# Second and third log-sum-exp layer: four of 49 gathered columns made by one-hot products on TensorE

**Profile.** The page is one execution under the profiler, slowest core; times in us unless marked ns, Lnnn a source line. Parts: engine busy times, 40 slices in busy tenths (PEclk is TensorE's granted clock), DMA queues, the critical chain, the costliest instruction groups (busy, mean ns, idle before and its releaser), DMA issues. The chain is left out here.

```text
span 18533.8 us, 219518 instructions
## 1 busy us (share of the span) xinstructions
PE 13216.7 (71%) x67614; PEld 8389.1 (45%) x67998; DVE 12423.4 (67%) x36095; ACT 2239.6 (12%) x3882; POOL 13108.6 (71%) x13911
## 2 busy tenths in 40 slices
PE   4555434443545449996898898894899689977997
PEld 2323312222222225554777777773455445544554
DVE  5777655665666656665788788885666566655666
ACT  2222222222223210001000000001000000000000
POOL 5777567775777747774777777774777577757776
PEclk6555555555555568887999999996888788877887
DMA  2333333332333322224999999993222222222222
GB/s 84 123 117 114 112 91 127 115 127 84 117 130 118 128 75 68 68 68 120 237 241 234 246 238 236 246 239 85 65 73 70 52 67 69 69 59 62 69 70 66
DMA packets 780802, 2214.20 MB, mean 119 GB/s; under 512 B 328971, under 2 KB 341933, under 8 KB 728029
## 3 DMA queue, kind: packets, MB, share of 16 engines
q1 hardware_dynamic: 202668, 1030.18, 16.7%
q0 software_dynamic: 437184, 506.22, 13.9%
q10 hardware_dynamic: 140336, 670.41, 13.6%
HBM read 1338.12 MB, written 867.64 MB: 119 GB/s over the span
## 5 line engine op out<-in xcount | busy, mean ns | idle before, releaser
L692 POOL DMA_INDIRECT got<-table,index x6024 | 5762.4, 957 | 1816.3 <-issue 1815.5
L652 PE MATMUL banks<-hot,parts 128*128 128x512 bf16 x18816 | 4447.1, 398 | 537.9 <-DVE kept_half L679 497.2
L692 POOL DMA_INDIRECT got<-table_a,index x3960 | 3750.1, 947 | 1191.8 <-issue 1190.9
L1488 PE MATMUL banks<-c_w,zt 64*128 64x256 f32 x28224 | 3356.4, 390 | 95.3 <-DVE logit L1546 51.3
L652 PEld LDWEIGHTS banks<-hot,parts 128*128 128x128 bf16 x19200 | 1973.5, 103 | 3000.0 <-DVE kept_half L679 560.1
L765 PE MATMUL banks<-ea,w 64*128 64x256 f32 (+1 forms) x1600 | 945.5, 692 | 2896.0 <-ACT hid L881 2845.3
L1488 PEld LDWEIGHTS banks<-c_w,zt 64*128 64x128 f32 x28224 | 2738.9, 192 | 519.7 <-DVE logit L1546 98.5
L574 DVE COPY index<-src_i 128x49 int32 x224 | 48.6, 217 | 3181.4 <-DMA got<-table,index 2231.3
L765 PEld LDWEIGHTS banks<-ea,w 64*128 64x128 f32 x1600 | 393.6, 305 | 3404.0 <-ACT hid L881 2973.5
L692 POOL DMA_INDIRECT xg<-table,index x1568 | 1486.0, 948 | 542.9 <-issue 477.6
L692 POOL DMA_INDIRECT qg<-table_q,index x1568 | 1489.5, 950 | 477.9 <-issue 466.6
(11 more groups left out here) (363 smaller groups left out, 11002.8 us busy)
## 6 DMA issues: line engine op xcount, KB each, us to landing
hc<-in_edge ACTq DMA_DIRECT2D x1576, 288.0 KB
record<-rec SPq DMA_DIRECT2D x96, 3136.0 KB, 14.5
wg<-edge_net SPq DMA_DIRECT2D x392, 512.0 KB, 15.7
record<-rec SPq DMA_DIRECT2D x96, 1617.0 KB, 5.8
edge_net<-net_out ACTq DMA_DIRECT2D x64, 2048.0 KB
record<-rec SPq DMA_DIRECT2D x29, 4032.0 KB, 16.1
got<-table,index POOLq DMA_INDIRECT x6024, 2.5
edge_net<-net_out ACTq DMA_DIRECT2D x32, 2176.0 KB
```

The costliest lines, as they stand in the source:

```text
L652: last = nc.tensor.matmul(bank[w][:, :], self.parts[:, k, j:j + 2, :].rearrange("p j f -> p (j f)"), self.hot[g][:, u, :], start=u == 0 an ...
L692: nc.gpsimd.indirect_dma_start(where[:, t, :], None, source, bass.IndirectOffsetOnAxis(ap=index[:, t:t + 1], axis=0)).then_inc(filled, 16)
L1488: last = nc.tensor.matmul(product[p % 2][:, c, :], zt[p % 2][c * D:(c + 1) * D, k, :], c_w[c * D:(c + 1) * D, k, :], start=k == 0, stop=k ...
```

**Old kernel.**

- median of 3 runs: 18,515.7 us (18,510.91 to 18,529.21)
- the profiled execution: 18,535.56 us, span 18,533.8 us
- TensorE busy: 13,216.7 us (71%)
- VectorE busy: 12,423.4 us (67%)
- ScalarE busy: 2,239.6 us (12%)
- GpSimd busy: 13,108.6 us (71%)
- mean granted TensorE clock: 0.738 of full speed

**Task.**

```python
def scatter_logsumexp(src, index, n, tau=TAU, eps=EPS):
    max_val = jax.ops.segment_max(scaled, index, num_segments=n)
    exp_val = jnp.exp(scaled - max_val[index])
    sum_exp = jax.ops.segment_sum(exp_val, index, num_segments=n)
    ...
h = x @ W_in.T + b_in
for i in range(L):
    src_feat = h[edge_src]
    agg = scatter_logsumexp(src_feat, edge_dst, N)
    hc = jnp.concatenate([h, agg], axis=-1)
    h_new = hc @ W_l[i].T + b_l[i]
    h_new = jax.nn.relu(layer_norm(h_new, gamma_l[i], beta_l[i]))
    h = ALPHA * h + (1.0 - ALPHA) * h_new
```

```python
wk = mlp2(edge_features, k_w1, k_b1, k_w2, k_b2)
wv = mlp2(edge_features, v_w1, v_b1, v_w2, v_b2)
```

**Change tried.** In the second and third layer the last 4 of a block's 49 columns are no longer gathered by GpSimd, except in the first two blocks. TensorE spreads the four columns' codes over the partitions into bank 2; VectorE compares them with 13 lane numbers, which gives 13 one-hot matrices of 128 x 512 in bf16; TensorE multiplies them with the three parts of the node table, 75 products into banks 0 and 1; VectorE keeps of the result what belongs to each edge; TensorE folds it into rows in bank 2; and ScalarE copies the rows into the buffer of the block after the next. Banks 0 to 2 are those of the first 30 features: the products of a block start when the sums of these features are done, and the next block's maxima go in after the rows have been copied out. Three of the 8 (second layer) or 9 (third layer) network products of a block stand ahead of the run of 75, the others behind it. The sums of the last 4 features move ahead of the one-hots. The codes are computed ahead of the first layer, once for 8 and once for 4 columns, instead of in the weighted-sum layer.

```diff
+UPPERS4, HOTS4, BY_PE4, BY_POOL4 = -(-NT // 4), 8, 4, T - 4
...
+        class ColumnsBesideNet:
...
+                self.code, self.rows = bank[2], bank[2][:, 0:BY_PE4 * D]
...
+            def spread_codes(self, pe, i, b):
+                pe.wait_ge(self.codes_here[b].sem, i * 32 + 32 + self.codes_here[b].base)
+                pe.wait_ge(top_freed.sem, i * 2 + (b + 1) + top_freed.base)
+                for t in range(BY_PE4):
+                    last = nc.tensor.matmul(self.code[:, t * P:(t + 1) * P], ident[0:BY_PE4, t:t + 1].to_broadcast([BY_PE4, P]), self.lane[b][:, :],
+                                            start=True, stop=True)
+                last.then_inc(self.spread.sem, 1)
+
+            def one_hots(self, v, i, b):
+                v.wait_ge(self.spread.sem, i * 2 + (b + 1) + self.spread.base)
+                for u in range(UPPERS4):
+                    if u >= HOTS4:
+                        v.wait_ge(hot_used.sem, i * (2 * (UPPERS4 - HOTS4)) + (b * (UPPERS4 - HOTS4) + u - HOTS4 + 1) + hot_used.base)
+                    v.tensor_scalar(self.hot[:, u % HOTS4, :], self.code, lanes[:, u:u + 1], None, ALU.is_equal).then_inc(self.hot_ready.sem, 1)
+
+            def pick(self, pe, i, b, u):
+                pe.wait_ge(self.hot_ready.sem, i * (2 * UPPERS4) + (b * UPPERS4 + u + 1) + self.hot_ready.base)
+                for k in range(3):
+                    for w in range(2):
+                        j = 4 * u + 2 * w
+                        if j < NT:
+                            stop = k == 2 and j + 4 >= NT
+                            last = nc.tensor.matmul(bank[w][:, :], self.parts[:, k, j:j + 2, :].rearrange("p j f -> p (j f)"), self.hot[:, u % HOTS4, :],
+                                                    start=u == 0 and k == 0, stop=stop)
+                            if stop:
+                                last.then_inc(self.picked.sem, 1)
+                if u < UPPERS4 - HOTS4:
+                    last.then_inc(hot_used.sem, 1)
+
+            def flags(self, v, i, b):
+
+                for n, w in enumerate((1, 0)):
+                    v.wait_ge(self.picked.sem, i * 4 + (2 * b + n + 1) + self.picked.base)
+                    v.scalar_tensor_tensor(self.kept_half[:, w, :], self.half[1 - b][:, :], halves[:, w:w + 1], bank[w][:, :],
+                                           ALU.is_equal, ALU.mult).then_inc(self.flagged.sem, 1)
+
+            def to_rows(self, pe, i, b):
+                pe.wait_ge(self.flagged.sem, i * 4 + (2 * b + 4) + self.flagged.base)
+                for t in range(BY_PE4):
+                    for w in range(2):
+                        last = nc.tensor.matmul(self.rows[:, t * D:(t + 1) * D], self.kept_half[:, w, t * P:(t + 1) * P], fold[:, 0, :],
+                                                start=w == 0, stop=w == 1)
+                last.then_inc(self.folded.sem, 1)
+
+            def land(self, s, i, b, got, done):
+                s.wait_ge(self.folded.sem, i * 2 + (b + 1) + self.folded.base)
+                s.wait_ge(done.sem, i + 2)
+                s.activation(got[:, BY_POOL4:T, :], self.rows.rearrange("p (t f) -> p t f", f=D), ACT.Copy).then_inc(self.landed.sem, 1)
+                s.wait_ge(self.landed.sem, i * 2 + (b + 3) + self.landed.base)
...
+                            g.wait_ge(done[1].sem, 1)
+                            step(g, hold(g), pool, 1)
+                            pool.base += 1
+                            for b in range(2):
+                                gathers(g, index[:, b, by_pool:T], got[b][:, by_pool:T, :], filled[b].sem, table)
                         with g.Fori(0, PAIRS) as i:
                             for b in range(2):
                                 g.wait_ge(pool.sem, pool.base + 2 * i + b)
 
                                 g.wait_ge(done[b].sem, i + 1)
                                 hold(g).then_inc(pool.sem, 1)
-                                gathers(g, index[:, b, :], got[b], filled[b].sem, table)
+                                gathers(g, index[:, b, 0:by_pool], got[b][:, 0:by_pool, :], filled[b].sem, table)
...
+                        def product(i, b, g):
+                            c, w = pairs[g]
+                            if g + 1 < n_pairs:
+                                hidden(i, b, g + 1)
+                            pe.wait_ge(net_relu.sem, pair(i, b, g) + net_relu.base)
+                            pe.wait_ge(net_out_ready.sem, pair(i, b, g - 1) + net_out_ready.base)
+                            if l == 0 and g == 0:
+                                pe.wait_ge(added.sem, i * 2 + (b + 2))
+                            nc.tensor.matmul(out_bank[:, 0:w * 2 * O], net_ones[:, :], b2[:, 0:w * 2 * O], start=True, stop=False)
+                            for k in range(w):
+                                last = nc.tensor.matmul(out_bank[:, k * 2 * O:(k + 1) * 2 * O], hid[g % 2][:, k * P:(k + 1) * P], w2[:, :],
+                                                        start=False, stop=k == w - 1)
+                            last.then_inc(net_done.sem, 1)
...
-                                for g, (c, w) in enumerate(pairs):
...
+                                early = n_pairs if l == 0 else 3
+                                for g in range(early):
+                                    product(i, b, g)
+                                if l > 0:
+                                    by_pe.spread_codes(pe, i, b)
+                                    g = early
+                                    for u in range(UPPERS4):
+                                        by_pe.pick(pe, i, b, u)
+                                    for g in range(g, n_pairs):
+                                        product(i, b, g)
+                                    by_pe.to_rows(pe, i, b)
...
+                            for r in range(4):
+                                shift = (10, 9)[r % 2]
+                                v.wait_ge(loaded.sem, loaded.base + 16 * (r // 2 + 1))
+                                if r > 0:
+                                    v.wait_ge(codes_kept.sem, 32 * r)
+                                v.tensor_scalar(digit_i[:, 0, :, :], src_rows[:, :, :], shift, 7, ALU.logical_shift_right, ALU.logical_shift_left)
+                                step(v, v.tensor_scalar(digit_i[:, 1, :, :], src_rows[:, :, :], P - 1, None, ALU.bitwise_and), coding, 4 * r + 1)
+                                step(v, v.tensor_tensor(codes[:, 0, :, :], digit_i[:, 0, :, :], digit_i[:, 1, :, :], ALU.add), coding, 4 * r + 2)
+                                step(v, v.tensor_scalar(digit_i[:, 0, :, :], src_rows[:, :, :], 7, (1 << (shift - 7)) - 1, ALU.logical_shift_right, ALU.bitwise_and), coding, 4 * r + 3)
+                                step(v, v.tensor_copy(codes[:, 1, :, :], digit_i[:, 0, :, :]), coding, 4 * r + 4)
+                        else:
+                            by_pe.split(v, h_sb, agg, parted, parting)
...
-                                v.tensor_copy(neg_a, neg_now)
...
-                                v.wait_ge(filled[b].sem, 16 * T * (i + 1))
+                                v.wait_ge(filled[b].sem, i * (16 * by_pool) + 16 * T)
+                                if l > 0:
+                                    v.wait_ge(by_pe.landed.sem, i * 2 + (b + 1) + by_pe.landed.base)
                                 next_index(v, index[:, b, :], i, b)
                                 v.wait_ge(kept[b].sem, 16 * i + 16)
                                 maxima(in_c, neg_b)
-                                maxima(in_a, neg_a).then_inc(maxed.sem, 1)
+                                if l > 0:
+                                    maxima(slice(0, n_a // 2), neg_b)
+                                    by_pe.flags(v, i, b)
+                                    maxima(slice(n_a // 2, n_a), neg_b).then_inc(maxed.sem, 1)
+                                else:
+                                    maxima(in_a, neg_b).then_inc(maxed.sem, 1)
                                 maxima(in_b, neg_b).then_inc(maxed.sem, 1)
...
-                                sums(top_a, in_a)
+                                if l == 0:
+                                    sums(top_a, in_a)
+                                else:
+                                    sums(top_a, in_a).then_inc(top_freed.sem, 1)
+                                    v.wait_ge(risen.sem, risen.base + three + 3)
+                                    sums(fall_c, in_c)
+                                    by_pe.one_hots(v, i, b)
                                 v.wait_ge(risen.sem, risen.base + three + 2)
-                                sums(top_b, in_b)
-                                v.wait_ge(risen.sem, risen.base + three + 3)
-                                sums(fall_c, in_c).then_inc(done[b].sem, 1)
+                                if l == 0:
+                                    sums(top_b, in_b)
```

(126 more changed lines are left out.)

18 lines of the change are left out of this document (5 added, 13 removed).

**Forecast.** GpSimd's gathers bound the kernel at 61.4 us a block; new loops of 64.1 and 67.7 us would replace them, 290 us slower, less 40 us for code work: +250 us, 18,760 us, range 18,430 to 18,980.

**After the run.**

| | before | after |
|---|---|---|
| median of 4 runs (the first table had three of them) | 18,522.5 us | 18,634.7 us |
| lowest to highest | 18,510.91 to 18,530.47 us | 18,630.34 to 18,645.93 us |

What follows compares the result with a forecast made beforehand.

Steps and rivals of the forecast that it cites:

- the loops: Second and third layer: chains through TensorE, ScalarE and VectorE would take 64.1 and 67.7 us a block, against 61.4 us.
- another loop took over from the gathers: Second and third layer: 45 gathers take 56.4 us, but products and the maxima's copy-in would set a longer block.
- the pace of the network products behind the run: TensorE after the 75 products: 3.69 us each at clock 0.50, 17.4 us for five, 21 us for six.
- rises to the end of the first features' sums: Each block: 12.7 us from the rises to the sums, then 6.4 us for half of the 60 sums.
- codes and first one-hot: Each block, ahead of the products: spreading the codes and making the first one-hot, estimated at 2.3 us.
- 75 products: TensorE's run in each block: 19.4 us, taken from 74 products that took 19.15 us.
- six network products: Third layer, TensorE behind the run: 21 us, at 3.69 us each apart from the first one or two.
- fold: TensorE, end of each block's chain: 3.5 us, from a fold of twice the size that took 7.09 us.
- landing and copy: End of each block's chain: rows land and ScalarE copies in the next block's maxima, 2.4 us.
- The other side that was named: TensorE stays fast, network products take 2.4 us, loops 57.5 to 60 us, kernel about 18,320 us; faster by over 0.2%: 0.20.
- periods alone: Second and third layer: blocks about 2.7 and 6.3 us longer, times 32 each, 290 us slower.
- moved code work: Code work goes from the sum layer to ahead of the first layer, behind its first gathers: about 40 us back.

**Why the prediction was right in the direction and wrong in the size.**

The prediction said 250 us slower; 112 us were measured. That the total came even so near is partly luck: the loops were put 2.9 and 3.8 us too long, and a cost that the prediction left out made up for some of it.

**Right: another loop took over from the gathers.** With 45 gathers instead of 49 GpSimd needs about 56.4 us for a block, and the prediction let none of that arrive: rows may be landed, and the next block's maxima copied into the banks, only after TensorE has done 75 products, the remaining network products and the fold. The trace after has VectorE reach the next block 0.2 us behind its own work instead of 21 us into a wait for gathers. Adding 25 products to the run lengthened the period by 5.1 us in the second layer and 4.5 us in the third, of 5.3 us of work, so TensorE's run is on the chain that sets the time.

**The step that failed: the pace of the network products behind the run.** The prediction read 3.69 us a product from a stretch at a granted clock of 0.50 and kept it for all but the first one or two: 17.4 us for the second layer's five, 21 us for the third's six. In the blocks read they took 11.7 and 12.4 us. The granted clock went from 0.50 to 1.00 within the run, and behind it a product took 2.21 us. In the third layer's block the clock stayed at 1.00 through the six products and the fold; in the second layer's it fell back 9.7 us behind the run, before the fifth product was done, and the fold took 3.52 us instead of 1.90. With all network products moved ahead of the run, the same products came every 3.69 us at 0.50, and the kernel took 19,081.8 us. The Trainium skill (TensorE: Matmul & The Clock Gate, What's actually happening) says that the gate throttles by default and activity releases it; the trace agrees for the run, with 0.50 before it and 1.00 after it. The error was to take the clock of a stretch with no such run ahead of it for the clock behind the run. Whether the products prolong the high clock is not shown; in the second layer it fell among them.

**The term that was missing: the wait for the network's store.** ScalarE copies the first network products ahead of the exponentials, and before it may, the last block's network output must have left for memory. With the late products that store is issued late too, 15.0 us behind the next block's copy of the index where it was about 11 us ahead of it, and ScalarE stood 9.1 us in that wait; the sums began 18.3 us after the first rise instead of 12.7 us. The Trainium skill (TensorE: Matmul & The Clock Gate, Architectural detail: the array is 16× 32×32, not 1× 128×128, under Engine queue depths) calls ScalarE's queue strictly first in, first out; the trace agrees, with exponentials that were ready and started only after the two network copies.

The third layer's period, term by term, as predicted and in the block read:

| term | predicted | measured |
|---|---|---|
| rises to the end of the first features' sums | 19.1 us | 24.8 us |
| codes and first one-hot | 2.3 us | 3.4 us |
| 75 products | 19.4 us | 18.6 us |
| six network products | 21 us | 12.4 us |
| fold | 3.5 us | 1.9 us |
| landing and copy | 2.4 us | 3.5 us |
| sum | 67.7 us | 64.6 us |

The second layer's loop was put at 64.1 us and came every 61.2 us.

The landing and copy include a load of ScalarE's function table, 1.28 us in every second block, that used to fall into its idle time.

**The other side that was named** was that the fast clock would last, a network product would take 2.4 us, and the kernel 18,320 us. The clock lasted for nearly all of the products, and one took 2.21 us; the wait for the store stood against it. With the store of the first four columns split off, so that this wait went, the period fell by 4.5 us in the second layer and 6.0 us in the third, and the kernel took 18,314.6 us, beside 18,539.3 us for the kernel before (ratio 0.9878, 0.9861 to 0.9894). That this lies so close to the named figure is partly luck: the layers' ends, which the figure leaves out, cost 58 us there.

**Missing too: what a layer costs at its ends.** The prediction summed periods alone, +290 us, less 40 us for moved code work. Between the last block of the second layer and the first of the third lie 44.9 us more than before, and 33.3 us more between the third layer and the weighted sum. At a layer's start GpSimd gathers the last 4 columns of the second block ahead of the first, 5 us, and two gathers there last 3.90 and 4.11 us instead of 0.95. At its end the last block takes from its index copy to its last sum 60.5 us in the second layer and 61.8 us in the third, instead of 39.9, with the one-hots and the waits for TensorE in it. Of the 40 us for the code work, an estimate for which the prediction gave no row, none was seen: the kernel reached the second layer's first block 2.6 us earlier, and with the change in the second layer alone the way from the third layer to the weighted sum, which the code work has left, took 309.9 us instead of 303.1. So the periods gave -20 and +64 us, and the ends +78 us: two errors of opposite sign.

**The main cause of the outcome:** the 5 us a block that GpSimd saved never reached the kernel's time, because a chain through TensorE, VectorE and ScalarE of 61.2 us in the second layer and 63.9 us in the third replaced gathers of 61.8 us, and the longer block costs again at each layer's ends. The part of that chain that could be taken out is ScalarE's wait for the network's store: without it the periods were 56.7 and 57.9 us, and the change was a gain of 1.2%. With the change in the second layer alone the kernel took 18,549.2 us, the same as before (ratio 1.0005, 0.9995 to 1.0014): the loss comes with the change in the third layer, which has one network product more in its chain. That run also divides the ends: its way from the second layer's last block to an unchanged third layer was 28.3 us longer than before, which leaves 16.7 us of the 44.9 to the changed start of the third layer. How much of these is owed to the gathers, the last block and the stores is not shown.

**What to carry to other kernels.**

When work moves from the engine that bounds a loop to another, write the new loop out in program order on every engine that it passes, with the waits of buffers that are handed back late: here a store that was issued later held up an in-order engine in the next block. Take an engine's pace from a stretch that has the same neighbours, since work that left TensorE's clock at 0.50 by itself ran for 9.7 us and more at 1.00 behind work that raised it. And a block with a longer latency costs once at every layer's end, even where its period is unchanged.

**What the runs showed of the hardware.**

**The clock.** In the second layer before the change TensorE was busy 11.13 of 12 us with network products and the granted clock stayed at 0.50. Behind the run of bf16 products the same products ran at 1.00: in a block of the third layer through the fold, with TensorE busy 13.13 of 15 us, in a block of the second only for 9.7 us, with TensorE busy 8.27 of 9.5 us, before the clock fell among them. So the clock of these products went by what ran ahead of them, and how long it lasts behind the run differs from block to block.

**Gathers beside VectorE.** At a layer's start VectorE splits the node table, with casts and subtractions of 128 x 3136. A gather's issue normally takes 0.94 us; the two that began within a subtraction of two operands ended only 0.8 us behind it (timeline of the kernel after):

```profile
2360.63 3.43 DVE L736 TENSOR_TENSOR hc<-hc,parts 128x3136 f32<-128x3136 f32 x1
2360.97 3.90 POOL L793 DMA_INDIRECT got<-table,index  x1 [0.30 <-issue]
2364.09 3.42 DVE L737 CAST parts<-hc 128x3136 bf16<-128x3136 f32 x1
2365.18 0.94 POOL L793 DMA_INDIRECT got<-table,index  x1 [0.30 <-issue]
...
2367.55 3.42 DVE L738 TENSOR_TENSOR parts<-hc,parts 128x3136 bf16<-128x3136 f32 x1
2367.68 4.11 POOL L793 DMA_INDIRECT got<-table,index  x1 [0.30 <-issue]
```

Beside the casts the gathers kept their 0.94 us. The Trainium skill (SBUF — State Buffer, SBUF: two separate sides) describes a pair of ports that VectorE and GpSimd lock for a whole instruction; a VectorE operation with two SBUF inputs takes it only against a GpSimd operation that reads SBUF. The two subtractions, with a gather that reads its index from SBUF beside them, agree; no run here took that apart.
